# Self and cross attention as one program, with the cross preparation inside the self attention tiles

**Profiler page.** The page is one execution under the profiler, slowest core; times in us unless marked ns, Lnnn a source line. Parts: engine busy times, 40 slices in busy tenths (PEclk is TensorE's granted clock), DMA queues, the critical chain, the costliest instruction groups (busy, mean ns, idle before and its releaser), DMA issues. The chain is left out here.

```text
span 2718.6 us, 49671 instructions
## 1 busy us (share of the span) xinstructions
PE 2289.6 (84%) x18258; PEld 1833.1 (67%) x18258; DVE 2051.2 (75%) x4418; ACT 1554.9 (57%) x3133; POOL 1493.3 (55%) x1529
## 2 busy tenths in 40 slices
PE   2787736999999999999999999999999999675566
PEld 1455525787877787777777778777787878553334
DVE  8988854778778777877877787787878787558763
ACT  5676615666666666666666666666666666321211
POOL 4433357666767676676667666766766654250000
PEclk7888868999999999999999999999999999987778
DMA  2001131100110101001100100111011000073100
GB/s 109 40 24 47 47 111 64 38 32 27 34 50 25 33 33 45 27 32 35 44 33 33 42 31 31 35 42 35 33 33 39 19 9 1 15 272 98 35 12 8
DMA packets 74623, 119.41 MB, mean 44 GB/s; under 512 B 21184, under 2 KB 56592, under 8 KB 73360
## 3 DMA queue, kind: packets, MB, share of 16 engines
q1 hardware_dynamic: 74384, 116.23, 12.5%
HBM read 94.20 MB, written 22.02 MB: 43 GB/s over the span
## 5 line engine op out<-in xcount | busy, mean ns | idle before, releaser
L75 PE MATMUL x_kc<-x_wk,x_ctxT 128*128 128x256 f16 x4992 | 624.0, 274 | 51.3 <-POOL x_ctxT L1011 38.5
L1033 POOL TENSOR_TENSOR x_kT<-x_kf,x_kT 128x512 f16<-128x512 f32 (+1 forms) x448 | 629.9, 1406 | 37.3
L75 PE MATMUL x_ox<-x_ctxp,x_pt 128*128 128x256 f16 x4992 | 619.1, 273 | 0.0
L1031 POOL TENSOR_SCALAR x_kT<-x_kf 128x512 f16<-128x512 f32 (+1 forms) x448 | 288.0, 643 | 584.0 <-ACT x_kf L1103 582.2
L75 PEld LDWEIGHTS x_kc<-x_wk,x_ctxT 128*128 128x128 f16 x4992 | 481.9, 98 | 131.0 <-issue 38.6
L75 PEld LDWEIGHTS x_ox<-x_ctxp,x_pt 128*128 128x128 f16 x4992 | 486.2, 98 | 70.4 <-DVE x_on L1364 14.4
L1091 ACT ACTIVATE x_kraw<-x_kc 128x512 f32<-128x512 f32 (+1 forms) x448 | 254.3, 568 | 427.6 <-PE x_kc L75 215.7
L1299 DVE TENSOR_REDUCE x_ss<-x_sq 128x4 f32<-128x512 f32 (+1 forms) x448 | 283.1, 643 | 231.3 <-ACT x_sq L1095 229.7
L1356 DVE TENSOR_TENSOR x_pt<-x_tp,x_pt 128x512 f16<-128x512 f32 (+1 forms) x512 | 297.7, 585 | 117.4 <-ACT x_pt L1130 113.5
L1103 ACT ACTIVATE x_kf<-x_tp,x_hv 128x512 f32<-128x512 f32 (+1 forms) x448 | 330.8, 755 | 75.7 <-PE x_tp L1182 72.2
L1217 PE MATMUL x_tp<-x_ident,x_pb 128*128 128x128 f32 x1664 | 256.5, 274 | 52.8 <-ACT x_pb L1124 50.6
(11 more groups left out here) (238 smaller groups left out, 3089.9 us busy)
## 6 DMA issues: line engine op xcount, KB each, us to landing
x_stage<-in_ctxT SPq DMA_DIRECT2D x32, 800.5 KB, 4.4
x_stage<-in_ctx SPq DMA_DIRECT2D x16, 896.0 KB, 5.1
x_stage<-in_ctx SPq DMA_DIRECT2D x16, 640.0 KB
scr_q<-a_qxT SPq DMA_DIRECT2D x8, 1024.0 KB, 3.8
x_qs<-scr_q SPq DMA_DIRECT2D x16, 512.0 KB, 5.4
scr_x<-x_catx SPq DMA_DIRECT2D x8, 512.0 KB, 2.6
f_area<-in_wprojT SPq DMA_DIRECT2D x4, 1024.0 KB, 10.0
f_cat<-scr_core SPq DMA_DIRECT2D x8, 512.0 KB, 6.8
```

Of the source, the lines that this page charges most:

```text
L75: last = pe.matmul(out, lhs[i], rhs[j], start=start and n == 0, stop=stop and n == len(parts) - 1)
L1031: gp.tensor_scalar(dst[0], src, 1.0, 0.0, ALU.mult, ALU.add).then_inc(khi_ready, 1)
L1033: gp.tensor_tensor(dst[1], src, dst[0], ALU.subtract).then_inc(kT_ready, 1)
```

**Timings so far.**

| | before |
|---|---|
| median of 3 runs | 2723.19 us (2719.99 to 2723.47) |
| the profiled execution, its own time | 2720.36 us |
| its span in the profile | 2718.6 us |
| mean granted TensorE clock | 0.937 of full speed |
| TensorE busy (PE) | 2289.6 us, 84% of the span |
| VectorE busy (DVE) | 2051.2 us, 75% |
| ScalarE busy (ACT) | 1554.9 us, 57% |
| GpSimd busy (POOL) | 1493.3 us, 55% |
| last instruction of the first program | about 377 us |
| first step of the second program, its scores | 453.5 us |

**Reference program.**

```python
# x: (16, 64, 256); ctx: (16, 1601, 256); 8 groups of 2 heads, head size 128
ln_out = _ln(x, ln_w, ln_b)
q  = _ln(fp8_linear(ln_out, wq).reshape(b, s, g, hpg, d), qln_w, qln_b)
k  = _ln(fp8_linear(ln_out, wk).reshape(b, s, g, d), kln_w, kln_b)
v  = fp8_linear(ln_out, wv).reshape(b, s, g, d)
core = _gqa(q, k, v)                       # self attention over 64 positions
qx = _ln(fp8_linear(ln_out, wqx).reshape(b, s, g, hpg, d), qxln_w, qxln_b)
kx, vx = split(einsum('bsi,oi->bso', ctx, w_kv_x))
kx = _ln(kx.reshape(b, sc, g, d), kxln_w, kxln_b)
xout = _gqa(qx, kx, vx)                    # cross attention over 1601 positions
catq = _div_clamp_fp8(concatenate([core, xout]), proj_smooth)
y = einsum('bsi,oi->bso', catq, wproj) * (proj_in_scale * proj_w_scale)
# then a block attention layer and a ternary feed-forward layer on y
```

**Change tried.** The first two programs become one block. Each engine runs straight from the self attention tiles to the cross attention. The buffers of the second are laid over those of the first that are dead by then, so some waits are added for buffers that overlap. Parts of the preparation move into the self attention tiles: key weights in tile 0, the features of the first context in tiles 2 to 5, the projection and square sums of the first keys in the last two tiles. The last self attention tile is quantised whole and not in two halves, after the first keys are scaled. The value weights are no longer split: ob is one f32 product for each half of the context's width, and the low part of onT and its subtraction on VectorE are gone. The semaphores of the self attention are cleared at the end of the cross attention and no longer at its start.

```diff
-def project_queries_and_self_attend(nc, a, scr_q, scr_core):
+def attend_self_and_cross(nc, a, scr_q, scr_core, scr_x):
...
+        FIRST_KEYS_PE = {(TILES - 2, "t", 1): (0,), (TILES - 2, "p", 3): (1,), (TILES - 2, "o", 3): (2,),
+                         (TILES - 2, "t", 9): (3,), (TILES - 1, "s", 1): (4,), (TILES - 1, "p", 3): (5,),
+                         (TILES - 1, "o", 1): (6,)}
+        FIRST_KEYS_ACT = {(TILES - 2, "t", 1): (0,), (TILES - 2, "p", 3): (1,), (TILES - 2, "t", 5): (2,),
+                          (TILES - 2, "t", 9): (3,), (TILES - 1, "x", 1): (4,), (TILES - 1, "p", 3): (5, 6)}
...
         @block.gpsimd
...
             for t in range(1, TILES - 1):
                 split_queries(t + 1)
+                if t == 1:
+                    low_keys(0)
+                    low_keys(1)
                 keep_core(t)
-            keep_core(TILES - 1, 0)
-            keep_core(TILES - 1, 1)
+                if t == 2:
+                    clear_pads(0, False)
+                if 2 <= t < 6:
+                    first_context(2 * t - 4)
+                    first_context(2 * t - 3)
+            gp.wait_ge(raw_ready, TILES * HU)
+            gp.wait_ge(core_ready, TILES - 1)
+            clear_pads(0, True)
+            gp.wait_ge(pads_ready, 4)
+            for n in range(4):
+                convert_piece(True, 0, 0, 0, 2, n, 8 + n + 1)
+            for i in range(KU):
+                split_unit(0, 0, i)
+            gp.wait_ge(q_stored, TILES * 16)
+            for A_ in range(2):
+                gp.memset(pb[:, A_, L:LP], 0.0).then_inc(pads_ready, 1)
+            for n in range(4):
+                convert_piece(True, 1, 0, 0, 3, n, 12 + n + 1)
+            keep_core(TILES - 1)
+            clear_pads(1, False)
+            gp.wait_ge(pads_ready, 8)
+            clear_pads(1, True)
+            gp.wait_ge(pads_ready, 10)
+            for half in range(2):
+                for n in range(4):
+                    convert_piece(False, half, 1, 1, 3 + half, n, 16 + 4 * half + n + 1)
...
         @block.tensor
...
                 elif kind == "ob":
                     g = ((j * 2 + o[1]) % G)
                     pe.wait_ge(onT_ready, J * 2 + o[1] + 1)
...
                     for k in range(KC):
-                        ins = products(pe, tp[:, bank, 0:P], [wv[:, p, k, g * D:(g + 1) * D] for p in range(2)],
-                                       [onT[:, p, k * P:(k + 1) * P] for p in range(2)], k == 0, k == KC - 1)
+                        ins = pe.matmul(tp[:, bank, 0:P], wv[:, k, g * D:(g + 1) * D], onT[:, k * P:(k + 1) * P],
+                                        start=k == 0, stop=k == KC - 1)
...
         @block.vector
...
-                elif kind == "oa":
-                    v.wait_ge(onThi_ready, J * 2 + o[1] + 1)
-                    v.tensor_tensor(onT[:, 1], tp[:, tp_bank(j, o), 0:C], onT[:, 0], ALU.subtract).then_inc(onT_ready, 1)
...
+            square_sum(0, 0, 6)
+            for n in range(K_OPS):
+                root(0, n)
+            normalise_keys(0, 0)
+            normalise_keys(0, 1)
+            v.wait_ge(y_ready, TILES * 4)
+            c.done(v.tensor_scalar(yb[:], yf[:], FP8_MAX, -FP8_MAX, ALU.min, ALU.max))
+            c.done(v.tensor_scalar(eb[:], yb[:].bitcast(U16), 0x7F80, None, ALU.bitwise_and))
+            square_sum(1, 1, 0)
+            c.done(v.tensor_scalar(yf[:], eb[:].bitcast(BF16), FP8_MIN_NORMAL, FP8_ROUND, ALU.max, ALU.mult))
+            square_sum(1, 1, 1)
+            v.tensor_tensor(mg[:], yf[:], yb[:], ALU.add).then_inc(core_rounded, 1)
```

More of the change, by code:

```diff
@@ L274, in project_queries_and_self_attend, with weights, rounded @@
         DVE_PER_TILE = ATTEND_OPS + 16
-        block = ctx.enter_context(nc.Block("a_blk"))
+        def weights(part, k, lo, hi):
+            return wp[:, part, k, lo:hi] if hi <= 5120 else wpv[:, part, k, lo - 5120:hi - 5120]
+        def rounded(m):
+            return xq[:, m] if m < 3 else xqv[:]
+        early.close()
+        SPT = 8
+        SPB = SPT // BT
+        STEPS = SPB * B
+        KU = 7
+        REM = L - 1536
+        A_CH = 4
+        TPB = 3
+        late = ctx.enter_context(ExitStack())
@@ new lines, in attend_self_and_cross @@
+        xy = xsb("y", [P, 2, NH * S])
+        xyb = xsb("yb", [P, NH * S], BF16)
+        xeb = xsb("eb", [P, NH * S], U16)
+        xyf = xsb("yf", [P, NH * S])
+        catx = xsb("catx", [P, NH, P], F16)
+        xsb("gap2", [P, 192])
+        wk = xsb("wk", [P, 2, KC, G * D], F16)
+        wkst = [stage[:, n, 0:1024] for n in range(2)]
+        tp = late.enter_context(nc.psum_tensor("x_tp", [P, TPB, 512], F32))
+        kc = late.enter_context(nc.psum_tensor("x_kc", [P, 512], F32))
+        s3 = late.enter_context(nc.psum_tensor("x_s3", [P, 1536], F32))
@@ new lines, in attend_self_and_cross @@
+        ox = late.enter_context(nc.psum_tensor("x_ox", [P, 512], F32))
+        ready = xsem("ready")
+        wkst_ready = [xsem(f"wst_ready{n}") for n in range(2)]
+        wv_loaded = xsem("wv_loaded")
+        setup = xsem("setup")
+        wk_wide = xsem("wk_wide")
+        wk_ready = xsem("wk_ready")
+        pads_ready = xsem("pads_ready")
+        xpassed = xsem("passed")
+        q_ready = [xsem("q_ready0"), xsem("q_ready1")]
+        stage_ready = [xsem("stage_ready0"), xsem("stage_ready1")]
@@ new lines, in wait_tp @@
+        def wait_tp(pe, t, j, o):
+            n = j * len(TP_STEP) + TP_STEP.index(o) - TPB
+            while n >= 0 or not is_first(t):
+                pt_, pj, po = (t, n // len(TP_STEP), TP_STEP[n % len(TP_STEP)]) if n >= 0 else \
+                    (t - 1, SPT + n // len(TP_STEP), TP_STEP[n % len(TP_STEP)])
+                if has(pt_, pj, po):
+                    s, value = read(pt_, pj, po)
+                    pe.wait_ge(s, value)
+                    return
+                n -= TPB
+            pe.wait_ge(kf_ready, KU)
@@ new lines, in chunks, with pieces @@
+        def chunks(i):
+            return range(2 * i, min(2 * i + 2, CH))
+        def pieces(rows, half, slot):
+            if rows:
+                for lo, hi in ([(0, 2), (2, 4), (4, 6), (6, 7)] if half == 0 else [(7, 9), (9, 11), (11, 12), (12, 13)]):
+                    n = L - 12 * P if hi == CH else P
+                    yield (stage[0:n, half, (lo - 7 * half) * C:(hi - 7 * half) * C],
+                           [ctxp[slot][0:n, p, lo:hi, :].rearrange("p c n -> p (c n)") for p in range(2)])
+            else:
+                for i in range(4):
+                    lo, hi = L * i // 4, L * (i + 1) // 4
+                    yield stage[:, half, lo:hi], [ctxT[slot][:, p, half, lo:hi] for p in range(2)]
@@ L348, in low_weights @@
                     gp.wait_ge(wide_ready, KC * (n - 4) + k + 1)
[L349 to L354, removed]
+                    gp.tensor_tensor(weights(1, k, n * 1024, (n + 1) * 1024), wst[n % 4][:, k],
+                                     weights(0, k, n * 1024, (n + 1) * 1024), ALU.subtract).then_inc(wvk_ready, 1)
@@ L361, in keep_core, with met, convert @@
                                            ALU.subtract)
                 ins.then_inc(core_ready, 1)
+            def met():
+                gp.sem_inc(xpassed, 1)
+            def convert(rows, half, b, slot, loads, n):
+                src, (hi, lo) = list(pieces(rows, half, slot))[n]
+                if n == 0:
+                    gp.wait_ge(stage_ready[half], 16 * loads)
+                met()
+                gp.tensor_scalar(hi, src, 1.0, 0.0, ALU.mult, ALU.add).then_inc(ctx_hi, 1)
+                return hi, lo, src
@@ new lines, in convert_piece, with split_unit @@
+            def convert_piece(rows, half, b, slot, loads, n, hi_count):
+                hi, lo, src = convert(rows, half, b, slot, loads, n)
+                gp.wait_ge(ctx_hi, hi_count)
+                gp.tensor_tensor(lo, src, hi, ALU.subtract).then_inc(ctx_ready if rows else ctxT_ready, 1)
+            def split_unit(JK, j, i):
+                cs = chunks(i)
+                n = len(cs) * P
+                gp.wait_ge(kf_ready, JK * KU + i + 1)
+                if i == 0 and not (isinstance(JK, int) and JK < 2):
+                    gp.wait_ge(sc_done, (JK - 1) * 2)
+                met()
+                src = kf[:, (j * KU + i) % 4, 0:2 * n].rearrange("p (g n) -> p g n", g=2)
+                dst = [xkT[j % 2][:, p, :, cs[0] * P:cs[0] * P + n] for p in range(2)]
+                gp.tensor_scalar(dst[0], src, 1.0, 0.0, ALU.mult, ALU.add).then_inc(khi_ready, 1)
+                gp.wait_ge(khi_ready, JK * KU + i + 1)
+                gp.tensor_tensor(dst[1], src, dst[0], ALU.subtract).then_inc(kT_ready, 1)
@@ new lines, in low_keys, with clear_pads @@
+            def low_keys(n):
+                gp.wait_ge(wk_wide, n + 1)
+                gp.tensor_tensor(wk[:, 1, n], wkst[n], wk[:, 0, n], ALU.subtract).then_inc(wk_ready, 1)
+            def clear_pads(slot, rows):
+                for p in range(2):
+                    if rows:
```

(135 more changed lines are left out.)

938 lines of the change are left out of this document (403 added, 535 removed), and 19 rows, old and new, of tables (ACT_ORDER, DVE_ORDER, ORDER, X_ACT_ORDER).

**Estimate beforehand.** The prediction took TensorE, 84% busy, to bound the long cross attention and VectorE the self attention before it. Its sum was 2723 - 33 (join) - 8 (lighter steps) + 2 (semaphores) = 2684 us, range 2658 to 2704 us.

**Effect.** Run time stayed within half a per cent, down by 0.44%.

The changed kernel takes 2712.25 us (median of 4 runs, 2709.2 to 2713.32) where the one before takes 2723.33 us (4 runs): a ratio of 0.9956, interval 0.9944 to 0.9969. It is faster by 11 us where 39 us were forecast, and lies outside the range of 2658 to 2704 us. The profiled execution took 2713.32 us, with a span of 2711.5 us.

A forecast was written before the change was run, and what follows sets the result against it.

The forecast's parts named there:

- 8 us from lighter steps: Cross attention steps: VectorE loses a 0.42 us subtraction a group, counted as 0.1 us a step, 8 us in all.
- The price inside the self attention tiles: Self attention tiles: the added cost falls on VectorE, from centring, square sums and slower neighbours, with -3 us for half a quantisation.
- centring 6 us: VectorE in the self attention tiles: centring the key weights costs about 6 us, 1.23 us for the subtraction alone.
- square sums 5 us: VectorE in the self attention tiles: square sums cost about 5 us.
- 3 us for slower neighbours: VectorE in the self attention tiles: some 3 us more for slower neighbours.
- took 3 us off: VectorE in the self attention: half a quantisation leaves the chain, -3 us.
- the first key transposes at 386 us: Join to the cross attention: first key transposes at about 386 us, first step at about 406 us, 46 us early.
- GpSimd's order at the join: GpSimd does other work before the second step's key splits: start near 428 us, 20 us long, second step near 448 us.
- the gain of 33 us: Join: the second step starts near 448 us where it began its scores at 481.3 us, a gain of 33 us.
- TensorE does no useful work up to 432.5 us: Kernel before, at the join: no useful TensorE work from 367 us to the first cross key transposes at 432.5 us.
- The slower outcome of 2740 us: f32 products cost 0.75 us a group, +32 us; GpSimd eats the join's gain; VectorE's additions stay; chance of slower 0.04.
- The later clearing of the semaphores: End of the kernel: clearing the semaphores there costs about 2 us.

**Why the prediction was wrong.**

The main cause of the small gain is that the self attention became 31 us longer where 11 us were forecast, and that is mostly because GpSimd and VectorE hold each other up: about 14 of the 20 us too many are such holds, 9.8 us that went away when GpSimd's work was moved in tiles 1 to 5, and 4.1 us read from the timeline of tile 0. The second cause is GpSimd's queue, which filled behind the join. The change took the join apart as meant and won 29.6 us at the first cross key transposes; 20 us of that were lost again in the next three steps, so that 9.6 us stayed. Of the 39 us forecast, 17 us were missing at those transposes, 4 us more at the start of the second step and 3 us in the third, and 8 us from lighter steps never came. That leaves 7 us, as the two profiled executions show; the medians are 11 us apart.

**The price inside the self attention tiles was put at 11 us; it was 31 us.** This is the step that failed first. The forecast summed durations of the new VectorE work (centring 6 us, square sums 5 us), counted 3 us for slower neighbours and took 3 us off. It put the first key transposes at 386 us; they came at 402.9 us. Tile 0, with the centring, became 8.7 us longer and the last two tiles, with the square sums, 6.8 us; these terms were short by 2.7 and 1.8 us. The term that was wrong by most is the 3 us for slower neighbours: tiles 1 to 5, in which VectorE had no new work, became 15.2 us longer. (From the last value product to the key transposes 5 us passed where the forecast's 386 us leaves 8 us, so 17 us of the 20 us arrive there.) VectorE ran the same number of instructions in a middle tile (105) and yet was busy for 35.5 us and not 33.7 us. The additional GpSimd work stood beside a chain of small dependent VectorE operations, or pushed GpSimd's last operation on a tile's attention result (the kept core) into it. In tile 1 two operations of the chain took 2.38 us each for 0.20 us of work; in a middle tile four took 0.45 to 0.83 us each, which makes up the 1.86 us more. With the same GpSimd work moved ahead of the split of the queries, VectorE's busy time fell to 33.7 us, tiles 1 to 5 took 9.8 us less, and the kernel took 2703.39 us, 9 us less. In tile 0 two operations of the centring were held beside the kept core, one on 8 elements for 2.19 us and not 0.17 us, one on 1024 elements for 3.32 us and not 1.23 us. With nearly all of the data taken out of the centring, operations on 8 to 32 elements took up to 2.3 us each there, the tile was still 5.8 us longer than before and the kernel took 2711.17 us.

About one microsecond a tile is a longer wait of VectorE for ScalarE's values, 3.50 us where it had been 2.46 us. The granted clock fell in four of tiles 1 to 5, from 0.86 to between 0.76 and 0.79, but that it is the cause is not shown. Tile 2 took 39.4 us at 0.87 and, in the run with the centring cut down, whose tile 2 has the same instructions, 39.6 us at 0.78.

**Which operations are held.** The Trainium skill, page "SBUF — State Buffer", section "Who interferes with whom", says that a VectorE instruction with two SBUF inputs contends with a GpSimd instruction that reads SBUF, that one in a two-port mode contends with GpSimd too, that the one which issues first keeps the shared ports for its whole instruction, and that a VectorE instruction with at most one SBUF input outside those modes does not contend. The trace agrees: 24 statistics operations took 4.73 us beside the kept core and 4.67 us with GpSimd idle, while the two-input operations of 0.20 us took 2.38 us. One hold in the trace was longer than one instruction: a key scaling on 1024 elements waited through three GpSimd instructions that followed each other without a pause, and took 6.17 us.

**GpSimd's order at the join was foreseen, the payback was not.** The forecast had the key splits of the second step start near 428 us and take 20 us; they started at 449.0 us and took 19.8 us. It put 42 us between the first two steps; it was 45.2 us. It then let the gain of 33 us stand. The second step's start was 12.4 us early, and the third cost 2.7 us more, so 9.6 us stayed. Of the 45.2 us of the first step, GpSimd was busy for 42.6 us; the first three steps together took 107.2 us where 87.1 us had been enough. Changing the order in its queue moved the wait to the third step and left 108.5 us (2716.98 us for the kernel). Moving 12 us of its work into the 14.5 us in which it had waited for the first keys brought the three steps to 93.4 us and the kernel to 2701.08 us. The granted clock and VectorE's slow key scaling were in the same stretch, but the step shortened by 11 us with the clock at 0.85 instead of 0.83, and TensorE's wait for the key scaling shortened by only 1.8 us.

**The 8 us from VectorE's lighter steps did not come.** The forecast took 0.1 us a step for the dropped subtraction; over 64 steps that is 6.4 us and not the 8 us of its sum. From the fourth step on, 54 of 58 steps have the same length in both kernels to within 0.02 us (29.86, 29.47, 31.00 and 29.86 us in turn), and the other four are not longer on average after the change. The subtraction was hardly waited for: in 800 us TensorE had stood 2.0 us for it, 0.07 us a step, and in the same stretch it stood 10.2 us for GpSimd's key splits after the change where it had stood 7.9 us. Nor did the f32 products cost anything, though they took 0.61 us a group instead of 0.50 us. The timelines of one step show why, first before and then after: TensorE waits for ScalarE's exponential behind these products anyway, and the wait is shorter by the 0.11 us that the products are longer.

```profile
1058.31 0.50 PE L75 MATMUL x_tp<-x_onT,x_wv 128*128 128x128 f16 x6
1059.59 0.63 PE L1217 MATMUL x_tp<-x_ident,x_pb 128*128 128x128 f32 x4 [0.78 <-ACT x_pb L1124]
```

```profile
1047.62 0.38 ACT L915 ACTIVATE x_onT<-x_tp 128x256 f32<-128x256 f32 x1
...
1047.88 1.54 ACT L903 ACTIVATE x_pb<-x_s,x_negm 128x1536 f32<-128x1536 f32 x1
...
1048.71 0.61 PE L1117 MATMUL x_tp<-x_onT,x_wv 128*128 128x128 f32 x4
...
1049.99 0.63 PE L1089 MATMUL x_tp<-a_ident,x_pb 128*128 128x128 f32 x4 [0.67 <-ACT x_pb L905]
```

This is the first of a step's two groups; behind the second one TensorE has no wait in either kernel, and what takes up its 0.11 us was not traced. The last two steps took 0.56 and 1.62 us longer after the change, and that stays unexplained.

**What else was off.** The forecast said that TensorE does no useful work up to 432.5 us. It stood still from 367 to 405.4 us and then projected the first keys, 13.5 us busy in 27 us; this is the work that the change had to fit into the last tiles. The slower outcome of 2740 us does not follow from its own terms either: 32 us for the products and 2 us for the semaphores with nothing gained at the join give 2757 us.

**What held.** The later clearing of the semaphores was put at 2 us. From the last store of the cross attention to the first load of the last program 5.3 us pass after the change and 3.0 us before, 2.3 us more; no run took the clearing out alone. That the first step waits for nothing of the preparation any more, and that the second waits for GpSimd, came as said.

**What the size comes to.** With both losses reduced together, by the same work in another order, the kernel took 2689.4 us, 31 us under the kernel before. That this is within 6 us of the forecast of 2684 us is in part luck: the 33 us that the forecast had at the join are there, but by another sum (the first key transposes at 392.9 us and not 386 us, the first step at 34.0 us and not 42 us), and nothing of its 8 us is. What stays open is the rest of tile 0 and of the last two tiles: no run moved the centring out of the kept core's way or the square sums elsewhere.

**What to carry to other kernels.**

Work moved onto an idle engine is priced by what it runs beside, not by its own length: before placing it, look for chains of small VectorE operations that such work holds, and put GpSimd's work beside statistics, reductions or waits. When a join is removed, draw up each engine's queue for the next few steps, and start what is ready in the time in which that engine still waits; an order changed inside a full queue only moved the wait here. And work taken from an engine gives nothing where TensorE hardly waited for it: read that wait (2.0 us in 800 us here) first.

**What the runs showed of the hardware.**

- A VectorE operation on 40 elements, 0.20 us alone, took 2.38 us twice in a row beside two GpSimd subtractions on 1024 elements, and one on 8 elements 1.97 us. The hold did not shrink with the operation.
- It goes both ways: in the self attention tiles of both kernels GpSimd's last subtraction for the query split took 3.07 us and not 1.16 us beside VectorE's addition on 2048 elements (2.58 us). A key scaling of the changed kernel took 6.17 us, 1.23 us elsewhere. It started behind one GpSimd subtraction and ended 1.1 us after the kept core's two (4.63 us), so it was held over three GpSimd instructions in a row:

```profile
428.17 0.70 POOL L656 TENSOR_TENSOR x_ctxp<-x_stage,x_ctxp 65x256 f16<-65x256 f32 x1
428.83 4.63 POOL L637 TENSOR_TENSOR a_catc<-a_mg,a_yf 128x1024 f16<-128x1024 f32 x2
...
428.37 6.17 DVE L1296 TENSOR_TENSOR x_kn<-x_kraw,x_rk 128x1024 f32<-128x1024 f32 x1
```
